# Constant tables and an expansion weight loaded in two halves by two issuing engines

### What is the reference?

```python
h = jnp.einsum('bsd,dh->bsh', x, W_exp) + b_exp
h = butterfly(h, up_weights, D_HIDDEN)        # 9 stages of 2x2 mixes over 512 features
h = jax.nn.gelu(h + up_bias, approximate=False)
h = butterfly(h, down_weights, D_HIDDEN)
y = jnp.einsum('bsh,hd->bsd', h, W_con) + b_con
return y + down_bias
...
x = x + 0.5 * ffn(layernorm(x))
x = x + attention(layernorm(x))               # Q, K, V, causal softmax, Z @ WO per head, summed
x = x + 0.5 * ffn(layernorm(x))
```

### What does the change do?

The columns are appended to the rows of the tables on the host, so that one tensor of 128 rows with 392 floats each takes the place of one with 352 and one with 40. This tensor and w_exp are each loaded as two transfers of 64 partitions: SyncE issues partitions 0 to 63 of both, ScalarE partitions 64 to 127 of both, and each begins with the tables. Whoever waited for the tables or the columns now waits for both halves of the joint tensor, and TensorE for both halves of w_exp. Nothing else is changed.

```diff
--- before.py
+++ after.py
@@ -117,7 +117,7 @@
     return slice(QUAD * r, QUAD * (r + 1))
 
 
-def build(nc, x, tables, w_exp, w_con, w_qk, w_v, w_o, cols, rows, out):
+def build(nc, x, tables, w_exp, w_con, w_qk, w_v, w_o, rows, out):
     ctx = ExitStack()
     with ctx:
         def sb(name, shape, dt=F32):
@@ -138,7 +138,8 @@
         HALF = sb("HALF", [128, U])
 
 
-        TAB = sb("TAB", [128, TABLE])
+        TAB = sb("TAB", [128, TABLE + COLS])
+        COL = TAB[:, TABLE:TABLE + COLS]
         E_UP = [sb(f"E_UP{n}", [128, C * 2 ** (n + 1)]) for n in range(1, FINE)]
         E_BOTH = [sb(f"E_BOTH{n}", [128, SIDES * C * 2 ** (n + 1)]) for n in range(1, COARSE)]
         E_DOWN = [sb(f"E_DOWN{n}", [128, C * 2 ** (n + 1)]) for n in range(1, FINE)]
@@ -163,7 +164,6 @@
         WQS = sb("WQS", [128, STACKS, D])
         WV = sb("WV", [128, D])
         WO = sb("WO", [128, 2, D])
-        COL = sb("COL", [128, COLS])
         BUP = sb("BUP", [128, C])
         BQS = sb("BQS", [128, STACKS])
         ROW = sb("ROW", [128, 4, D])
@@ -204,7 +204,6 @@
         wqk_in = sem("wqk_in")
         wv_in = sem("wv_in")
         wo_in = sem("wo_in")
-        cols_in = sem("cols_in")
         rows_in = sem("rows_in")
         out_sent = sem("out_sent")
         const_ready = sem("const_ready")
@@ -311,8 +310,9 @@
 
         @block.sync
         def _(sp):
-            sp.dma_start(TAB[:, :], tables).then_inc(tab_in, 16)
-            sp.dma_start(WEXP[:, :, :].rearrange("p c d -> p (c d)"), w_exp).then_inc(wexp_in, 16)
+            top = slice(0, 64)
+            sp.dma_start(TAB[top, :], tables[top, :]).then_inc(tab_in, 16)
+            sp.dma_start(WEXP[top, :, :].rearrange("p c d -> p (c d)"), w_exp[top, :]).then_inc(wexp_in, 16)
             sp.dma_start(X[0][:, :, :].rearrange("p u d -> p (u d)"), x).then_inc(x_in, 16)
             sp.dma_start(WCON[:, :, :].rearrange("p c e -> p (c e)"), w_con).then_inc(wcon_in, 16)
             sp.dma_start(WQK[:, :, :].rearrange("p n e -> p (n e)"), w_qk).then_inc(wqk_in, 16)
@@ -372,7 +372,7 @@
                     pool.wait_ge(x_ready, U * (n - 1) + u + 1)
                 pool.tensor_tensor(XB[n][:, u, :], X[n][:, u, :], bias, ALU.add).then_inc(xb_ready, 1)
 
-            pool.wait_ge(tab_in, 16)
+            pool.wait_ge(tab_in, 2 * 16)
             for n in range(1, FINE):
                 size = C * 2 ** (n + 1)
                 at = level_at(AT_DOWN, C, n)
@@ -391,7 +391,7 @@
                                E_BOTH[COARSE - 2][:, C * NA:].rearrange("p (c a) -> p c a", c=C).unsqueeze(3).to_broadcast([128, C, NA, NB]),
                                IN_B[:, :].unsqueeze(1).unsqueeze(1).to_broadcast([128, C, NA, NB]), ALU.mult).then_inc(m_down_ready, 1)
 
-            pool.wait_ge(cols_in, 16)
+            pool.wait_ge(tab_in, 2 * 16)
             pool.wait_ge(wcon_in, 16)
             for cc in range(2):
                 pool.tensor_scalar(PARTD[:, 0, 2 + cc, :], WCON[:, cc, :], COL[:, COL_DN8 + 4 * cc + 1:COL_DN8 + 4 * cc + 2],
@@ -434,7 +434,9 @@
 
         @block.scalar
         def _(act):
-            act.dma_start(COL[:, :], cols).then_inc(cols_in, 16)
+            low = slice(64, 128)
+            act.dma_start(TAB[low, :], tables[low, :]).then_inc(tab_in, 16)
+            act.dma_start(WEXP[low, :, :].rearrange("p c d -> p (c d)"), w_exp[low, :]).then_inc(wexp_in, 16)
             act.wait_ge(const_ready, 1)
             act.activation(DUMMY[:, :], HALF[:, 0:1], ACT.Gelu)
 
@@ -452,7 +454,7 @@
                                    scale=COL[:, COL_UP8 + 4 * cc + 2 * a + half:COL_UP8 + 4 * cc + 2 * a + half + 1])\
                        .then_inc(diag_ready, 1)
 
-            act.wait_ge(cols_in, 16)
+            act.wait_ge(tab_in, 2 * 16)
             act.wait_ge(ident_ready, 1)
             diagonals(DIAGONALS)
 
@@ -655,7 +657,7 @@
                                   before.rearrange("p (c k) -> p c k", c=blocks).unsqueeze(2).to_broadcast([128, blocks, 2, 2 ** n]),
                                   ALU.mult).then_inc(e_both_ready, 1)
 
-            dve.wait_ge(tab_in, 16)
+            dve.wait_ge(tab_in, 2 * 16)
             up_level(1)
             both_level(1)
             up_level(2)
@@ -681,7 +683,7 @@
             def mixed(dst, src, col, part, done):
                 dve.scalar_tensor_tensor(dst, src, COL[:, col:col + 1], part, ALU.mult, ALU.add).then_inc(done, 1)
 
-            dve.wait_ge(cols_in, 16)
+            dve.wait_ge(tab_in, 2 * 16)
 
             for nb in range(2):
                 dve.wait_ge(fold_done, 2 * nb + 2)
@@ -871,7 +873,7 @@
                 pe.transpose(XNT_BANK[n][u][:, 0:128], XN[:, u, :], IDF[:, :]).then_inc(xnt_done, 1)
 
 
-            pe.wait_ge(wexp_in, 16)
+            pe.wait_ge(wexp_in, 2 * 16)
             pe.wait_ge(m_up_ready, 1)
             for c in range(C):
                 ins = pe.matmul(MID_BANK[c // 2][:, c % 2 * (D + 1):(c % 2 + 1) * (D + 1)],
@@ -1174,8 +1176,8 @@
 
 def build_program():
     nc = bass.Bass("TRN2", target_bir_lowering=False)
-    shapes = [("x", (128, U * D)), ("tables", (D, TABLE)), ("w_exp", (D, C * (D + 1))),
-              ("w_con", (128, C * D)), ("w_qk", (D, 2 * STACKS * D)), ("w_v", (D, D)), ("w_o", (D, 2 * D)), ("cols", (D, COLS)), ("rows", (4 * D,))]
+    shapes = [("x", (128, U * D)), ("tables", (D, TABLE + COLS)), ("w_exp", (D, C * (D + 1))),
+              ("w_con", (128, C * D)), ("w_qk", (D, 2 * STACKS * D)), ("w_v", (D, D)), ("w_o", (D, 2 * D)), ("rows", (4 * D,))]
     ins = [nc.dram_tensor(name, shape, F32, kind="ExternalInput").ap() for name, shape in shapes]
     out = nc.dram_tensor("out", (S, D), F32, kind="ExternalOutput").ap()
     build(nc, *ins, out)
@@ -1205,9 +1207,9 @@
                           [b.T for v in (L0_attn_bQ, L0_attn_bK) for b in stacked(np.asarray(v).reshape(1, D))], axis=1)
     w_o = np.asarray(L0_attn_WO)
     rows = np.concatenate([np.asarray(v) for v in (L0_ffn_b_con, L0_ffn_down_bias, L0_attn_bO, L0_attn_bV)])
-    shared = {"tables": tables, "w_exp": w_exp, "w_con": np.asarray(L0_ffn_W_con).reshape(C, 128, D).transpose(1, 0, 2).reshape(128, -1),
+    shared = {"tables": np.concatenate([tables, cols], axis=1), "w_exp": w_exp, "w_con": np.asarray(L0_ffn_W_con).reshape(C, 128, D).transpose(1, 0, 2).reshape(128, -1),
               "w_qk": np.concatenate(stacked(L0_attn_WQ) + stacked(L0_attn_WK), axis=1), "w_v": np.asarray(L0_attn_WV),
-              "w_o": np.concatenate([np.tile(w_o, (H, 1)), np.tile(np.pad(w_o, ((0, QUAD - DH), (0, 0))), (D // QUAD, 1))], axis=1), "cols": cols, "rows": rows}
+              "w_o": np.concatenate([np.tile(w_o, (H, 1)), np.tile(np.pad(w_o, ((0, QUAD - DH), (0, 0))), (D // QUAD, 1))], axis=1), "rows": rows}
     shared = {n: np.ascontiguousarray(a) for n, a in shared.items()}
     x = np.asarray(L0_attn_x)
     maps = [{"x": np.ascontiguousarray(x[n].reshape(U, 128, D).transpose(1, 0, 2).reshape(128, -1)), **shared} for n in range(CORES)]
```

### What did one profiled run look like?

The page is one execution under the profiler, slowest core; times in us unless marked ns, Lnnn a source line. Parts: engine busy times, 40 slices in busy tenths (PEclk is TensorE's granted clock), DMA queues, the critical chain, the costliest instruction groups (busy, mean ns, idle before and its releaser), DMA issues.

```text
span 56.7 us, 1474 instructions; the slowest of 8 cores (54.8 to 56.7 us)
## 1 busy us (share of the span) xinstructions
PE 49.4 (87%) x353; PEld 35.1 (62%) x356; DVE 34.0 (60%) x104; ACT 37.5 (66%) x110; POOL 23.7 (42%) x46
## 2 busy tenths in 40 slices
PE   2998799999999959977899999999979986699930
PEld 0331799888898237933576776867746653268920
DVE  0609826888605734799988939979599347520120
ACT  0919726667979917799989796896869511047800
POOL 3795346979886610096997300000000003680000
PEclk9999999999999999999999999999999999999999
DMA  0395964000000000000000000000000000000011
GB/s 0 82 251 142 267 199 173 0 0 6 0 0 17 6 0 0 0 0 0 6 16 13 12 0 12 0 0 0 0 6 0 12 0 6 0 0 0 0 46 46
DMA packets 1720, 1.87 MB, mean 33 GB/s; under 512 B 368, under 2 KB 1200, under 8 KB 1712
## 3 DMA queue, kind: packets, MB, share of 16 engines
q1 hardware_dynamic: 1568, 1.76, 11.9%
q10 hardware_dynamic: 144, 0.02, 0.2%
HBM read 1.58 MB, written 0.13 MB: 30 GB/s over the span
## 4 chain that ended last, share of the span: by engine, by line
PE 58%; DVE 13%; issue 11%; DMA 5%; ACT 4%; POOL 3%; DVEq 1%; ACTq 0%; POOLq 0%
PE P L1030 9%; PE P L917 7%; PE P L1009 7%; PE P L1047 6%; DMA TAB<-tables 5%; PE P L926 5%; PE P L905 4%; PE P L877 4%; PE P L887 3%; PE P L1006 2%; PE P L936 2%; DVE NM L771 2%; POOL RS L367 2%; PE P L1076 2%; PE P L894 2%
## 5 line engine op out<-in xcount | busy, mean ns | idle before, releaser
L549 ACT ACTIVATE PX<-P,NM 128x128 f32<-128x128 f32 (+1 forms) x32 | 11.2, 428 | 1.7 <-DVE NM L771 1.5
L865 PE MATMUL P<-const-bfloat16-1.0 128*128 128x512 bf16 x25 | 8.7, 479 | 1.2 <-PEq L1176 1.1
L367 POOL TENSOR_TENSOR RS<-MV,HALF 128x1 f32<-128x1 f32 x4 | 2.2, 560 | 17.2 <-DVE MV L624 17.2
L771 DVE TENSOR_REDUCE NM<-P 128x2 f32<-128x512 f32 (+2 forms) x13 | 8.3, 645 | 1.9 <-PE P L1009 1.8
L1009 PE MATMUL P<-KM,QP 128*128 128x512 f32 (+1 forms) x26 | 9.1, 434 | 0.0
L1030 PE MATMUL P<-IDF,PX 128*128 128x128 f32 x48 | 7.5, 275 | 1.0 <-ACT PX L549 0.6
L1030 PEld LDWEIGHTS P<-IDF,PX 128*128 128x128 f32 x48 | 5.5, 140 | 3.2 <-issue 2.4
L420 POOL TENSOR_SCALAR KM<-KS,HM 128x256 fp32r<-128x256 f32 x6 | 5.5, 935 | 4.4 <-DVE KS L741 4.4
L781 DVE COPY PT<-P 128x512 f32<-128x512 f32 (+1 forms) x9 | 5.6, 627 | 0.4 <-issue 0.4
L865 PEld LDWEIGHTS P<-const-bfloat16-1.0 128*128 128x128 bf16 x27 | 3.1, 116 | 4.1 <-issue 3.3
L490 ACT ACTIVATE HT<-P,BUP 128x128 f32<-128x128 f32 x16 | 4.8, 367 | 1.0 <-PE P L917 0.9
(11 more groups left out here) (115 smaller groups left out, 93.7 us busy)
## 6 DMA issues: line engine op xcount, KB each, us to landing
WEXP<-w_exp SPq DMA_DIRECT2D x1, 258.0 KB, 3.5
WCON<-w_con SPq DMA_DIRECT2D x1, 256.0 KB, 4.8
WQK<-w_qk SPq DMA_DIRECT2D x1, 256.0 KB, 5.9
ROW<-rows SPq DMA_DIRECT2D x1, 256.0 KB, 6.1
TAB<-tables SPq DMA_DIRECT2D x1, 176.0 KB, 3.0
X<-x SPq DMA_DIRECT2D x1, 128.0 KB, 4.0
WO<-w_o SPq DMA_DIRECT2D x1, 128.0 KB, 5.9
KM<-KS SPq DMA_DIRECT2D x8, 8.0 KB
```

Source lines behind the costliest of these rows:

```text
L549: ins = act.activation(PX[:, i % 2, n * keys:(n + 1) * keys], S_BANK[i % 3][:, n * keys:(n + 1) * keys], ACT.Exp, bias=NM[:, i % 3, n:n + ...
L771: dve.tensor_reduce(NM[:, i % 3, 0:n], S_BANK[i % 3][:, 0:width(i)].rearrange("p (n k) -> p n k", n=n), AX.X, ALU.max, negate=True).then_i ...
L865: pe.matmul(bank[:, :], ONES[:, 0:128], ONES, start=True, stop=True)
```

### How fast was the old version?

| | before |
|---|---|
| median of 3 runs | 57.72 us (57.36 to 57.84) |
| the profiled execution's own time | 58.28 us |
| span of its slowest core, core 4 | 56.7 us |
| spans of the eight cores | 54.8 to 56.7 us |
| granted TensorE clock | 0.999 to 1.000 of full speed on every core |
| TensorE matmul, VectorE, ScalarE, GpSimd busy | 87%, 60%, 66%, 42% of the span |

### Did it help?

Change in run time: +2.9%.

| | before | after |
|---|---|---|
| median | 57.78 us (57.36 to 58.40, 4 runs) | 59.44 us (59.22 to 60.39, 4 runs) |
| ratio | | 1.029, 95% interval 1.019 to 1.039 |
| span of the slowest core in the profiled execution | 56.7 us (core 4) | 57.6 us (cores 0 and 2) |
| granted TensorE clock, mean of a core | 0.999 to 1.000 | 0.970 on cores 0, 2 and 4, 1.000 on the others |

The change made the kernel slower by 1.7 us, where 0.3 us less was forecast. Ratios and their intervals leave out executions in which the cores of one die ran slow or the time was well above the fastest, so they can differ from the quotient of the medians.

What follows compares the result with a forecast made beforehand. The prediction took the kernel's start to be bound by the first transfer, the tables, with TensorE's chain following without slack. It summed 57.72 - 0.3 = 57.4 us, 8 times in 10 between 56.8 and 57.9.

Steps and rivals of the forecast that it cites:

- What the tables gain at landing passes whole to the end: Kernel start: TensorE's chain runs without slack from 6.04 us, so the tables' gain or loss at landing passes almost whole through.
- Two queues with full-length rows recover 0.2 to 0.4 us of the ramp: First transfer: 196 KB in two halves on two queues, without short rows, recovers most likely 0.3 us.
- w_exp has a microsecond of room: Before the first matmuls: w_exp there at about 5.0 us, wanted at 6.04, so it does not stop a half-microsecond advance.
- The way to a slower kernel: Tables' landing: if ScalarE's queue is simply later, its half lands at 4.3 us, kernel 58.0 us; slower by over 1% 0.13.
- The delay of ScalarE's table load: ScalarE at the start: a second transfer issued ahead delays its table load by about 0.45 us, still done before the columns land.

### Why was the prediction wrong?

The main cause is the splitting of the first two loads, the tables and w_exp, into halves of 64 partitions on two issuing engines. With the columns merged into the tables and both tensors loaded whole by SyncE the kernel took 58.50 us, beside before at 58.46. A transfer of 64 partitions is slower to issue than one of 128 (0.55 to 0.58 us against 0.39), and its first packet starts at 2.4 us, not at 2.1. w_exp lands 1.4 us later (6.4 us on the mean of the cores, before 5.0). It ends up behind the tables as the last thing that TensorE waits for, on the slowest core at 7.3 us. And in the idle time ahead of the folding TensorE can lose its clock: in each of the five executions on record of the kernel after, one to four cores show a mean granted clock of 0.97.

Slow issue and start account for only a part of the 1.4 us. Told apart by their size in the traces, the first and the middle packets of w_exp start 0.3 us later than before (3.2 and 3.8 us against 2.9 and 3.6 on the mean), and the last ones 1.3 us later (5.7 against 4.5). Why the last rows are so late stays open.

With 15 warming matmuls in place of 10 and nothing else changed, w_exp landed nearly as late (6.1 us on the mean) and the kernel took 58.32 us (58.14 to 58.94) in place of 59.44 (59.22 to 60.39), and in its traced execution all eight cores folded at full speed. By these medians 1.1 us of the 1.7 are the clock, but they come from two comparisons: beside the 59.44 before took 57.78 us, beside the 58.32 it took 58.34. The trace of the kernel after gives 0.8 and 1.0 us for the clock (6.73 and 6.91 us of folding on its two slowest cores, 5.91 at full speed). The late start is then about the other half; 58.32 is 0.9 us above the executions of before on the same chip that took 57.20 to 57.50.

The steps of the prediction, in turn:

1. *What the tables gain at landing passes whole to the end.* That a shift of the start passes to the end is true: from the first feed-forward matmul to the end every core of every kernel took 43.3 to 43.7 us. But the tables gained nothing. VectorE started on them at 4.19 us on the mean, before at 3.88.

2. *Two queues with full-length rows recover 0.2 to 0.4 us of the ramp.* This step failed first. It took for granted that a half costs no more to issue and to start than a whole. The issue of half the tables took 0.55 to 0.58 us and that of the whole 0.39, and from 2.0 to 2.5 us the cores moved 26 GB/s on the mean where before they moved 108. By 4.0 us 365 KB had come, before 457. Both kernels have a weak stretch from 4.5 to 5.5 us (108 GB/s before, 88 after). Of the 454 KB of tables, columns and w_exp 7 KB were still to start at 4.5 us before, and 46 KB after. With all four halves issued by SyncE alone each issue again took 0.56 to 0.60 us and the kernel took 59.76 us, so the slow issue is the form's, not the second queue's. A second queue does not help the ramp either: with whole transfers, tables from SyncE and w_exp from ScalarE, issues were short (0.38 to 0.41 us), but by 3.0 us the cores had moved 100 KB on the mean, before 188, and the kernel took 59.95 us. Columns merged into the tables with whole transfers took 58.50 us beside before at 58.46, so it is not the merging.

3. *w_exp has a microsecond of room.* This step failed too, and with it the larger part of the time. The room was there before on the core read (landed at 5.0 us, wanted at 6.04), but not on every core. On core 7 w_exp landed at 5.5 us and on core 2 at 5.8, and there it was already what TensorE waited for last:

```profile
6.07 1.23 PE L877 MATMUL P<-WEXP,M_FINE_UP 128*128 128x129 f32 x8 [0.54 <-DMA WEXP<-w_exp]
```

The forecast carried the landing of before over to a transfer that was issued later, in another form and with a second queue beside it. It moved by more than the room. With w_exp whole again and only the tables in halves it still landed at 6.0 to 7.4 us and the kernel took 59.44 us, beside before at 58.46.

4. *The way to a slower kernel: ScalarE's queue is simply later, its half of the tables lands at 4.3 us, 58.0 us.* The later half of the tables did land at 3.9 to 4.5 us, and VectorE started 0.3 us later on the mean. It was the smaller part; the larger came from w_exp, which the sentence did not suspect. Nor was it one queue that was simply later: by the packets the last rows of the tables, and of w_exp, were SyncE's on six of eight cores and ScalarE's on the slowest. The delay of ScalarE's table load was 0.8 us, not 0.45, and cost nothing, as it ended at 3.7 us, ahead of the tables.

5. *The clock* did not enter the sum at all; it was put at nothing without a reason. On the core whose rows the forecast rested on, the first eight w_exp matmuls took 2.06 us:

```profile
6.04 2.06 PE L877 MATMUL P<-WEXP,M_FINE_UP 128*128 128x129 f32 x8 [0.52 <-DVE M_FINE_UP L666]
```

and on core 0 of the same execution 1.13 us:

```profile
6.10 1.13 PE L877 MATMUL P<-WEXP,M_FINE_UP 128*128 128x129 f32 x8 [1.17 <-DVE M_FINE_UP L666]
```

That was the warning: the folding already sat on the edge of TensorE's two speeds, and core 4 was the slowest core for that reason, with 7.10 us of folding where five cores had 5.91 to 6.01. On core 4 the clock had not come up yet: its ten warming matmuls took 4.42 us, 0.44 each, where five in the middle of the kernel after take 1.25, 0.25 each. The 1.00 that the view shows for core 4 there is no measurement, as the trace holds no clock record of it before 10.1 us.

After the change TensorE sat idle for 2.14 us on core 0, and the granted clock, which had come up to 1.00, fell to 0.50 of 2.4 GHz, that is to 1.2 GHz, from about 8.6 to 12 us of the span. In this execution the three cores with 1.87 to 2.33 us of idle time ahead of the folding lost the clock, and the five with 0.58 to 1.41 us kept it. The length of the gap alone does not decide: with w_exp whole and the tables in halves one core idled for 1.80 us and folded at full speed, and another for 0.93 and folded at half. The Trainium skill, TensorE: Matmul & The Clock Gate, section Part 1: The HAM clock gate, has these two levels and says that the lower one is the state at rest, which activity of the engine lifts; by that rule a load that lands late costs twice, and the trace agrees with the 6.53 to 6.91 us that the three cores at 0.970 took to fold against 5.91 or 5.92 on the other five.

What stays open: why a half takes 0.58 us to issue and why transfers behind it come late even when they are whole; and what the weak stretch around 5 us is. Holding back all that follows x did not remove it (105 and 93 GB/s in the two halves of the stretch from 4.5 to 5.5 us, w_exp's last half at 5.8 to 6.7 us), so it is not the transfers queued behind x; x itself was never held back. The two queues with whole transfers show no such stretch there (250 and 219 GB/s) but delay the tables by 1.3 us. With all four halves from SyncE it lies elsewhere, at 3.5 to 4.5 us (88 and 96 GB/s).

### What carries over to other kernels?

Splitting a load by partitions over two queues bought no bandwidth here (365 KB by 4.0 us, before 457); it doubles the number of issues, and each half was dearer to issue than the whole. What the first consumer needs should have the engines to itself: 258 KB started beside the tables made those 1.3 us later. Where warming matmuls bridge the wait for a load, a change that can delay the load has to be priced with the gap behind the last of them, on every core, and the number of warming matmuls set anew.

### What did the runs show of the hardware that was not expected?

- The first transfer of 64 partitions took 0.55 to 0.59 us to issue, a first one of 128 partitions 0.38 to 0.41, with one queue or two at work. The second half on a queue took 0.57 to 0.83 us with two queues and 0.56 to 0.58 with one, and a whole transfer right behind halves 0.57 to 0.82; only the ones after that were back at 0.42 to 0.47 on most cores.
- Two halves of one tensor, issued 0.03 us apart on two queues, landed up to 2.6 us apart (4.7 and 7.3 us), and either queue's half can be the late one. With one semaphore for both, the view of landings does not tell which; the packets of each queue do.
- The first packet of a first transfer of 64 partitions started at 2.3 to 2.5 us, that of 128 partitions at 2.0 to 2.2 us on 22 of 24 cores, with the issue begun at 1.05 us in both.
- A view can show a granted clock of 1.00 while matmuls run at half speed: on core 4 of before 2.06 us for the eight that take 1.13, on core 3 with w_exp whole and the tables in halves 7.70 us of folding. The trace has no clock record of core 4 before 10.1 us and none at all of core 3. The durations tell the speed where the record is missing.
